# Fused attention and expert layer: the order and the limits in which queued expert steps are issued

### Which function is being tuned?

```python
q = phi(x @ Wq.T + bq); k = phi(x @ Wk.T + bk); v = x @ Wv.T + bv   # 16 heads of 64
# linear attention in chunks of 128 tokens, a state S, z carried from chunk to chunk
num = tril(q k^T) v + q S ;  den = sum(q * (cumsum(k) + z))
S, z = S + k^T v, z + sum(k)
x = layernorm(x + (num / den) @ Wo.T + bo)
# 8 experts of 1024 x 1024, computed for every token, two of them kept by weight
gates = softmax(x @ gate_w.T + gate_b); w = gates where among the top 2, else 0
x = layernorm(x + sum_e w[e] * (x @ expert_w[e].T + expert_b[e]))
```

### What was edited?

The queue now has the bias steps first. The drain no longer stops at a head step whose chunk isn't ready: it passes over it to the next step that is, and stops at an expert step whose weight load hasn't been emitted. The drain between the projection waves has a limit of 2 steps instead of 3, the first of the two drains of a scan chunk is gone, and 6 steps instead of 12 are held for the next superchunk.

```diff
@@ proj_qk, after each wave
-                ffn_drain(s_cur[0], limit=3)
+                ffn_drain(s_cur[0], limit=2)
@@ ffn_drain
-            step = ffnq[0]
-            c = step[-1]
-            if c <= ffn_done_c[0]:
-                pick = 0
+            for i, step in enumerate(ffnq):
+                c = step[-1]
+                if step[0] == "e" and (so * NMAT + 4 + step[1]) >= wptr[0]:
+                    break
+                if c > ffn_done_c[0]:
+                    continue
+                pick = i
+                break
@@ the queue of a superchunk
+            for cc in range(CPS):
+                stt_val[cc] = None
+                ffnq.append(("b", cc))
             for e_i in range(NE):
                 exp_cnt[e_i] = 0
                 for cc in range(CPS):
                     ffnq.append(("e", e_i, cc))
-            for cc in range(CPS):
-                stt_val[cc] = None
-                ffnq.append(("b", cc))
@@ scan, chunk c
                 prev_attn_evs = numden_div(s, c)
-                if stage >= 4:
-                    ffn_drain(s, limit=2)
@@ after the scan
-            hold = 12 if s + 1 < nsc else 0
+            hold = 6 if s + 1 < nsc else 0
             ffn_drain(s, limit=max(0, len(ffnq) - hold))
```

### Where does the old version spend its time?

The page is one execution under the profiler, slowest core; times in us unless marked ns, Lnnn a source line. Parts: engine busy times, 40 slices in busy tenths (PEclk is TensorE's granted clock), DMA queues, the critical chain, the costliest instruction groups (busy, mean ns, idle before and its releaser), DMA issues.

```text
span 3033.2 us, 26553 instructions; the slowest of 8 cores (3000.8 to 3033.2 us)
## 1 busy us (share of the span) xinstructions
PE 1928.6 (64%) x10144; PEld 900.4 (30%) x10144; DVE 997.0 (33%) x1456; ACT 542.9 (18%) x686; POOL 142.9 (5%) x265
## 2 busy tenths in 40 slices
PE   1555444845796458855588457865588654885586
PEld 0222211322343223332233223322233322332232
DVE  0333221433233423243233423334233432343334
ACT  1321111222012220122102210122201221022200
POOL 1000000000000000000000000000000000000000
PEclk8666777967798669976799678986699767996688
DMA  5520455320323114320233204231042302332031
GB/s 183 206 106 14 179 216 208 111 76 8 139 94 143 42 42 153 109 107 7 95 127 111 77 8 144 98 140 35 36 155 96 116 14 83 139 111 77 8 139 56
DMA packets 63346, 303.93 MB, mean 100 GB/s; under 512 B 8172, under 2 KB 8428, under 8 KB 43766
## 3 DMA queue, kind: packets, MB, share of 16 engines
q1 hardware_dynamic: 34326, 163.80, 15.7%
q0 software_dynamic: 28896, 138.43, 12.4%
HBM read 260.26 MB, written 41.94 MB: 100 GB/s over the span
## 4 chain that ended last, share of the span: by engine, by line
PE 51%; DMA 17%; DVE 13%; ACT 10%; issue 8%; DVEq 1%; POOL 0%; ACTq 0%; SPq 0%; POOLq 0%
PE q L912 26%; DMA wb<-escr 7%; PE q L744 6%; PE q L381 4%; DMA wb<-ewT 4%; PE q L457 4%; DMA xtl<-xT 4%; PE q L750 2%; PE q L463 2%; PE q L562 1%; ACT L835 1%; DVE x1f L926 1%; DVE x1f L764 1%; DVE S_f L634 1%; ACT wb L263 1%
## 5 line engine op out<-in xcount | busy, mean ns | idle before, releaser
L912 PE MATMUL q<-wb,x1t_bf 128*128 128x512 bf16 x4096 | 990.5, 407 | 124.4 <-DVE x1f L926 109.9
L912 PEld LDWEIGHTS q<-wb,x1t_bf 128*128 128x128 bf16 x4096 | 420.8, 104 | 682.8 <-issue 263.8
L926 DVE SCALAR_TENSOR_TENSOR x1f<-q,w_all,x1f 128x1024 f32<-128x1024 f32 x256 | 327.7, 1283 | 559.7 <-PE q L912 559.7
L381 PE MATMUL q<-xt_bf,wb 128*128 128x512 bf16 x1024 | 260.1, 407 | 212.6 <-DMA wb<-escr 126.9
L381 PEld LDWEIGHTS q<-xt_bf,wb 128*128 128x128 bf16 x1024 | 99.6, 102 | 367.3 <-issue 277.5
L744 PE MATMUL q<-wb,attnTb 128*128 128x512 bf16 x512 | 167.3, 500 | 44.7 <-ACT attnTb L735 44.7
L404 ACT ACTIVATE etmp<-q,bqc_s 128x512 f32<-128x512 f32 x64 | 44.7, 699 | 765.6 <-PE q L381 756.9
L197 POOL DMA_DIRECT2D wb<-escr x126 | 67.2, 534 | 1825.7 <-PE q L912 672.0
L562 PE MATMUL q<-qt_bf,ktz 128*128 128x128 bf16 x512 | 53.3, 286 | 141.2 <-DVE qtz L540 141.2
L764 DVE TENSOR_TENSOR x1f<-q,x0c 128x1024 f32<-128x1024 f32 x32 | 39.2, 1224 | 280.7 <-PE q L750 280.7
L805 PE MATMUL q<-id_bf,x1c_bf 128*128 128x128 bf16 x256 | 32.8, 307 | 151.1 <-ACT x1c_bf L798 151.1
(11 more groups left out here) (84 smaller groups left out, 1594.9 us busy)
## 6 DMA issues: line engine op xcount, KB each, us to landing
wb<-escr SPq DMA_DIRECT2D x70, 1024.0 KB, 5.5
wb<-escr POOLq DMA_DIRECT2D x70, 1024.0 KB, 7.7
wb<-ewT SPq DMA_DIRECT2D x16, 2048.0 KB
escr<-wb SPq DMA_DIRECT2D x12, 2048.0 KB, 8.1
xtl<-xT POOLq DMA_DIRECT2D x64, 256.0 KB, 3.7
x0c<-x POOLq DMA_DIRECT2D x32, 512.0 KB, 4.4
out<-osb POOLq DMA_DIRECT2D x32, 512.0 KB, 3.0
wb<-escr SPq DMA_DIRECT2D x56, 256.0 KB, 2.9
```

The costliest lines, as they stand in the source:

```text
L381: fn = lambda e, src=src, k=k, f=f: e.matmul(quad[2 + (f % 4) // 2][:, ((f % 4) % 2) * 512:((f % 4) % 2 + 1) * 512], src[:, k * 1024 + f * ...
L912: fn = lambda e, src=src, k=k, c=c, qi=qi, hh=hh: e.matmul(quad[qi][:, hh * 512:(hh + 1) * 512], x1t_bf[:, c * 1024 + k * 128: c * 1024 + ...
L926: e.scalar_tensor_tensor(x1f[:, c * 1024:(c + 1) * 1024], quad[qi][:], w_all[:, c * 8 + e_i: c * 8 + e_i + 1], x1f[:, c * 1024:(c + 1) * 1 ...
```

### How long did it take before?

| | |
|---|---|
| median of 3 runs | 3042.08 us (3039.98 to 3104.76) |
| the profiled execution, its own time | 3034.78 us |
| its span (slowest core) | 3033.2 us |
| PE busy | 1928.6 us (64%) |
| DVE busy | 997.0 us (33%) |
| ACT busy | 542.9 us (18%) |
| DMA, mean over the span | 100 GB/s |
| granted TensorE clock, mean of the slowest core | 0.785 |
| chain that ended last, by engine | PE 51%, DMA 17%, DVE 13%, ACT 10%, issue 8% |
| in it: expert matmuls (L912) | 26% |
| in it: weight loads from the bf16 copy | 7% |
| PE idle before the q and k projection matmuls (L381) | 212.6 us, of it 126.9 us until a weight load |

### What was predicted before the run?

PE was taken to set the pace, with holes where projection waves wait for weights and in the serial scan. 7 + 8 + 2 + 7 - 13.5 = 10.5 us, 73 us in 7 transitions, gave 2969 us, range 2915 to 3020.

### What happened to the run time?

New time over old: 0.9725, so faster.

The changed kernel takes 2956.36 us (median of 8 runs, 2951.11 to 2960.04) against 3040.95 us measured beside it. The ratio is 0.9725 (95% interval 0.9713 to 0.9736): faster by 2.75%, about 84 us. The profiled execution has a span of 2955.0 us against 3033.2 us, 78 us less.

What follows compares the result with a forecast made beforehand.

Steps and rivals of the forecast that it cites:

- 10.5 us less per transition: Sum of the gains and the dearer scan at each of 7 transitions between superchunks, 73 us in all.
- let the scan and the expert phase cancel: In the last superchunk, gain and cost were forecast to cancel.
- Superchunk 0 had been put down as unchanged: The first superchunk was forecast to be held by its weights.
- Wq, 7 us a transition: Before the first q wave: two steps of expert 6 run while Wq loads, 7 us off each of 7 transitions.
- Wk, 8 us: First k wave: expert 6 is freed a wave earlier, so Wk arrives in time, 8 us off each transition.
- Bias steps leaving the projection phase, 2 us: Projection phase: bias steps leave it, about 2 us off each transition.
- two steps fewer behind the expert phase's first stall, 7 us: Expert phase: it loses two steps behind its first stall, 7 us less each time.
- The scan, 13.5 us dearer: Scan: 6 expert steps instead of 3, plus 3 bias steps, in line with the chain; 4.5 us per chunk, three chunks.
- The way to the other side: Rival: scan steps cost about 7 us a chunk, Wk saves nothing; each transition loses 7 us, about 3090 us.

### Why was the prediction right?

**The main cause.** The kernel became faster because the loads of the next superchunk's Wq and Wk now start ahead of work that doesn't need them. With those two loads put back behind the steps they followed before, and all else of the change kept, the kernel took 1.0046 of the time before (1.0029 to 1.0064) instead of 0.9725: the whole gain was gone. Alone, Wq's load two steps later cost 51 us and Wk's load behind the second q wave 64 us. In the trace the first q wave went from about 15.5 to 9.1 us and the first k wave from 15.1 to 7.07 us; PE's idle time until a weight load before these matmuls fell from 126.9 to 45.0 us, and with both loads put back it was 119.3 us.

**The time.** Forecast were 2969 us and a range of 2915 to 3020; measured were 2956 us. In the middle superchunks the forecast of 10.5 us less per transition met 10.4 us (353.9 to 343.5 us a superchunk). That it met so closely is in part luck: the q and k projection gave 9 us more than forecast, and the expert phase and the transposes behind the projection together 8.6 us less (see below). The 78 us between the two spans are 6 x 10.4 = 62 us there and 23 us in the last superchunk, less 8 us in superchunk 0 (479.3 to 487.6 us). In the last superchunk the forecast let the scan and the expert phase cancel, and nearly they did (11.6 us more, 13.1 us less); the rest is its transition. Superchunk 0 had been put down as unchanged. Of its 8 us 4.8 stand in the scan, which has more steps now, but without expert steps in the scan it still took 485.2 us, so they are left open.

**Wq, 7 us a transition.** Right. The forecast said that two steps of 3.55 us would run while Wq loads. The wave became 6.4 us shorter, and delaying that load by two steps alone lengthened it by 7.4 us.

**Wk, 8 us.** Right. The forecast said that expert 6 would be freed a wave earlier and Wk arrive in time. Wk's load began 13.5 us ahead of the first k wave instead of 6.6 us, and no wait stood before or in that wave. Delaying that load alone lengthened the k wave by 8.2 us (15.3 against 7.07) and the two expert steps behind it by 1.7 us.

**Bias steps leaving the projection phase, 2 us, and two steps fewer behind the expert phase's first stall, 7 us.** Right in sum and not in place. The stages outside the scan went from 194.7 to 170.3 us (78.0 + 26.0 + 90.7 against 52.0 + 30.3 + 88.0), 24.4 us less, where 7 + 8 + 2 + 7 = 24 was forecast. The run behind the stall lost nothing: 304 matmuls in 67.37 us before, 304 in 67.57 us after. The two steps went from between the projection waves, where 8 expert steps became 6, so the q and k projection gave 26.0 us and not the 17 of the forecast. The expert phase has one step less ahead of its stall, but the stall became longer (9.31 to 15.54 us in the superchunk shown), and that stage gave 2.7 us. The bias steps took about 8 us out of the q and k projection (0.53 us behind the first k wave, 7.5 us behind the second, a wait of 5.35 us among them). Of this 4.3 us were given back: the transposes of k now wait for the last wave's evacuation, which three bias steps behind that wave had partly covered.

**The scan, 13.5 us dearer.** Right, 13.9 us (159.2 to 173.1). The step behind it was that steps placed behind the gates are in line with the chain and cost their own time. It holds: taking the six expert steps out of the scan made the kernel 35 us faster than the changed one (ratio 0.9610 to the kernel before, against 0.9725), since they cost 23.2 us per superchunk in the scan and 16.2 us in the expert phase. Two things make up the difference. One is the clock: PE comes to these steps cold. In windows of the trace after, the granted clock was 0.67 in the scan, 0.87 in the expert phase and 1.00 in the projection waves (start:end and length, then busy us of PE, PEld, DVE, ACT and POOL, then clock, DMA share and GB/s):

```profile
1563.00:1613.00 50.00, 44.45 (x208) 20.04 (x207) 18.30 (x22) 19.05 (x32) 3.74 (x7) 1.00 0.47 159
1635.00:1812.00 177.00, 91.66 (x621) 47.28 (x619) 65.83 (x119) 38.00 (x47) 6.36 (x12) 0.67 0.14 51
1812.00:1902.00 90.00, 73.93 (x322) 32.20 (x322) 29.02 (x29) 0.00 (x0) 6.92 (x13) 0.87 0.40 145
```

A pair of expert steps takes 9.96 us in the scan and 7.07 us between the projection waves. The two pairs alone (matmuls of L912: busy us of PE and PEld, clock, DMA share, GB/s):

```profile
1696.20:1706.20 10.00, 9.96 (x32) 3.71 (x32) 0.71 0.01 2
1566.60:1573.40 6.80, 6.80 (x32) 3.02 (x31) 1.00 0.00 0
```

In the 10 us ahead of the first pair PE was busy for 2.15 us and the clock was 0.50. The Trainium skill, in "TensorE: Matmul & The Clock Gate", Part 1: The HAM clock gate, says that PE runs at 1.2 GHz after idling and at 2.4 GHz once it has been busy. The trace agrees: 0.50 is the lower level and 1.00 the upper, and the pair in the scan, with a mean of 0.71, ran partly at each.

The other is the wait ahead of the long run of expert steps, which became about 5 us shorter when the steps left the scan: from the last gate to the run it took 15 to 17 us instead of 18 to 23, with the loads of x landing faster (the last section has the rows).

**The way to the other side.** The forecast's rival, about 3090 us, needed a Wk that still comes late beside other loads. It doesn't: no wait for weights stands before the k wave in the trace after. Its other half, that each chunk's scan would cost about 7 us more, 21 us a superchunk, didn't come either: 13.9 us were measured, and the second step of a pair takes 4.7 us (9.96 - 5.28).

**What the change was worth in parts.** The lower hold and limit alone, on the kernel before, took 0.9801 of its time. The look-ahead that puts six expert steps into the scan costs 1.15% of it (0.9725 against 0.9610 without). The best kernel here is the change without that look-ahead.

### What carries over to other kernels?

With rotating weight slots, the last use of one matrix is the start of another's load, so the order of the work decides how long each load has. Put steps that need neither between that last use and the first use of the new matrix; here two steps of 3.55 us ahead of one load's wave and a wave of 7.07 us ahead of the other's were worth 98 us, which is what putting both loads back cost. Work moved to a place where an engine idles isn't free if it stands in line with the chain there: look at what the following instruction waits for, at the clock that the engine has at that point, and at the load that the step's end sets off.

### What did the runs show of the hardware?

A weight of 2 MB came in much more slowly in small serial pieces. Wq and Wk are loaded in eight pieces of 256 KB over two queues (SP's and POOL's), each queue issuing a piece when its last one has landed; the others as two halves of 1 MB, one on each queue. DMA issues of before from 1560 to 1640 us (KB each, median us from issue to landing):

```profile
wb<-escr SPq DMA_DIRECT2D x8, 256.0 KB, 3.1
wb<-escr POOLq DMA_DIRECT2D x8, 256.0 KB, 3.2
wb<-escr SPq DMA_DIRECT2D x2, 1024.0 KB, 7.0
wb<-escr POOLq DMA_DIRECT2D x2, 1024.0 KB, 7.8
```

Four pieces in line on each queue make at least 4 x 3.1 = 12.4 us, and the chain of waits before shows 0.48 us between one landing and the next issue on POOL's queue; the first q wave of before, which waits for this, took about 15.5 us, while a matrix in two halves, issued side by side, was in after 7.0 to 7.8 us. The Trainium skill, "DMA: Bandwidth & Descriptors", Anatomy of one DMA — SWDGE (gpsimd) path, gives a DMA issued by GpSimd a fixed cost of about 2.0 us beside its bytes. By that page a piece of 256 KB on POOL's queue would take an estimated 2.6 us; the row shows 3.2 us. No run loaded Wq or Wk in halves, so what the small pieces cost the kernel isn't shown.

In the kernel without expert steps in the scan, the loads of x for the next superchunk landed faster: median 3.2 us for 256 KB over the whole run against 4.9 us in the changed kernel, and the expert phase's first wait, from the last gate to its long run of steps, took 15 to 17 us against 18 to 23 us. The number and size of those loads is the same. What differs is what runs beside them. DMA issues of the changed kernel from 1810 to 1836 us:

```profile
xtl<-xT POOLq DMA_DIRECT2D x6, 256.0 KB, 5.9
wb<-escr SPq DMA_DIRECT2D x1, 1024.0 KB, 5.8
```

And those of the kernel without expert steps in the scan, over the same loads (1763 to 1785 us):

```profile
xtl<-xT POOLq DMA_DIRECT2D x6, 256.0 KB, 2.9
```

With three of its steps in the scan, expert 0 is done with the first expert step behind the last gate (at 1819.4 us), and that sets off the next expert's load in the middle of the x loads. Without them expert 0 is done only behind the wait, and SP issues its half of that load at 1793.05 us, when the last x piece has long landed. This is a reading of the traces and no run moved that load alone. It can't be the whole of it: the first pair of x pieces, issued at 1813.3 us ahead of that load, took 5.0 us too. It is a part of why six steps cost the expert phase only 16.2 us.
